# A decoder layer with mixture of experts on one core: the self-attention's output product in two steps, its last division in halves, and new orders of the loop

## The chip, the cores and the metric

The kernel runs on one core of one Trainium2 chip. The metric is the device time of one execution in microseconds (us); the median of the runs is given. The engines are named TensorE (PE; its weight loads are PEld), VectorE (DVE), ScalarE (ACT), GpSimd (POOL) and SyncE (SP, which only issues DMAs here).

## The reference

A decoder layer over x (8 sequences of 512 tokens, 256 wide) and a context of the same shape, in float32. Cut to what matters:

```python
x = layernorm(x + self_attention(x))         # 16 heads of 16, 4 key/value groups, not masked
x = layernorm(x + cross_attention(x, ctx))   # 16 heads of 64, causal mask, scores / 8
x = layernorm(x + experts(x))                # 64 experts, top 8, capacity 128, and a shared expert

def self_attention(x):
    q, k, v = x @ Wq + bq, x @ Wk + bk, x @ Wv + bv
    attn = softmax(einsum('bghnd,bhsd->bghns', q, k) / 4)
    out = einsum('bghns,bhsd->bghnd', attn, v)     # to (b, n, 256)
    return out @ Wo + bo
```

## The kernel before, in words

The work is done a sequence at a time, in stages that overlap two sequences. The first stage does the self-attention of sequence 0. A loop of seven passes follows: pass b does the cross-attention, the gate and the shared expert of sequence b, and beside them the self-attention of sequence b + 1. The last stage does what is left for sequence 7, then come the experts over all tokens, then the last norm.

Each engine has its own instruction queue, written as a list of events. For the loop the lists are tables written out by hand: `LOOP_TENSOR`, `LOOP_SCALAR` and `LOOP_VECTOR`, a word for each event, and `LAST_*` for the last stage. The first stage's lists come from `first_stage` and `self_attention_timeline`. An engine's `part` function turns an event into instructions, or into nothing where that engine has no branch for it. Semaphores tie the engines together, so an order changes no result, only who waits.

The events that matter here:

- `k1`, `q1`, `v1`: keys, queries and values of self-attention. `V2:n` (0 to 7): an eighth of the values of cross-attention for the next sequence, two matmul calls of 512 columns (L872, four records), emptied by ScalarE or, for n = 1 and 3, VectorE.
- `M:g,i` (group g 0 to 3, i 0 to 7): scores of self-attention, from which VectorE takes row maxima (L1372, two per event). `NT:g` turns the maxima of a group; ScalarE copies them, and SP puts them beside the queries (`place_maxima`). `X:g,i`: the scores again, turned, less the maximum, and ScalarE's exponential (L1182, two per event). `PV1:g,k`: times the values, into the PSUM tile `T` (L939). `E1:g`: ScalarE copies the group to `zT` (L1185), the sum of the exponentials being one of its rows.
- `RS:g`: the division of group g. TensorE spreads the row of sums over the rows of the head with one matmul (L946). VectorE takes the reciprocal of that bank into `rwide` (L1378), releases the bank, and multiplies `zT` by it (L1381). `rwide` is one buffer, so a division waits for the one before it (`z_divided`).
- `o1:0`, `o1:1`: the output product, two tiles of 128 tokens each. It sums over the four groups, so it needs all divisions; VectorE adds it to the residual and takes the statistics of the norm (L1396, L1268). `ln1`, `norm1` and `x1T` follow (aggregate, normalise, turn), with `K2:0` and `K2:1` beside them.
- `Q2`, `K2`, `S2`, `R2`, `T2`, `PV2`, `o2h`, `o2`, `ln2`, `norm2`, `x2T`: cross-attention; per step n of 32 the scores (S2), VectorE's maximum, ScalarE's exponential, VectorE's division (R2), the transposes (T2) and their copy. `gate`, `rank`, `ug`, `uu`, `down`: gate and shared expert.

Two kinds of PSUM banks bound the order. All small uses (`G_USES`) take turns on the two banks of `G`, in the order of TensorE's list: a use writes the bank of the use two before it and waits until that one has been released (function `bank`):

```python
g = at.g[use, n]
need = {g % 2: g - 2}
...
pe.wait_ge(g_done[parity], 1 + at.half_g + k // 2 + 1)
```

M, X and S2 (`S_USES`) take turns on two slots of `S` in the same way. So moving an event in TensorE's table also changes which bank each later event gets.

The line that holds the output product back:

```python
pe.wait_ge(z_divided, KV1 * (at.after + 1))
```

Of the kernel before, what the change touches and what calls it, by code (L numbers as in the profile page):

```python
# [122 lines left out]
def first_stage(engine):  # L123
    t = HEAD + [("V2", n) for n in range(4)]
    t += self_attention_timeline(0, {AHEAD - 1: [("V2", n) for n in range(4, 8)]}, {})
    return t + first_norm(engine, [("K2", 0), ("K2", 1)])
# [5 lines left out]
    S2:8 T2:6 q1:0 T2:7 S2:9 Q2:3 T2:8 S2:10 PV2:1 S2:11 S2:12 T2:9 q1:1 T2:10 K2:4 S2:13 T2:11 Q2:4 T2:12 S2:14
    S2:15 PV2:2 k1:0 S2:16 S2:17 T2:13 K2:5 T2:14 Q2:5 T2:15 S2:18 S2:19 PV2:3 S2:20 T2:16 v1:0 T2:17 K2:6 T2:18
    S2:21 Q2:6 T2:19 S2:22 S2:23 T2:20 PV2:4 T2:21 K2:7 T2:22 S2:24 S2:25 T2:23 Q2:7 T2:24 S2:26 S2:27 PV2:5 T2:25
    S2:28 T2:26 S2:29 S2:30 T2:27 S2:31 T2:28 M:0,0 T2:29 T2:30 PV2:6 T2:31 M:0,1 M:0,2 PV2:7 M:0,3 M:0,4 o2h:0 o2:0
    M:0,5 o2h:1 M:0,6 M:0,7 o2:1 M:1,0 ln2:0 M:1,1 NT:0 V2:0 V2:1 X:0,0 M:1,2 x2T:0 M:1,3 V2:2 M:1,4 x2T:1 X:0,1
    M:1,5 M:1,6 M:1,7 gate:0 NT:1 X:0,2 X:0,3 ug:0 PV1:0,0 X:0,4 PV1:0,1 X:0,5 M:2,0 M:2,1 uu:0 X:0,6 M:2,2 ug:1
    M:2,3 X:0,7 uu:1 rank:0 X:1,0 M:2,4 M:2,5 X:1,1 ug:2 PV1:0,2 PV1:0,3 M:2,6 X:1,2 V2:3 X:1,3 M:2,7 PV1:1,0 X:1,4
    M:3,0 uu:2 X:1,5 M:3,1 PV1:1,1 X:1,6 NT:2 M:3,2 ug:3 X:1,7 M:3,3 uu:3 X:2,0 M:3,4 PV1:1,2 M:3,5 RS:0 X:2,1
    PV1:1,3 M:3,6 X:2,2 V2:4 X:2,3 M:3,7 down:0 X:2,4 X:2,5 PV1:2,0 NT:3 V2:5 PV1:2,1 PV1:2,2 X:2,6 X:2,7 down:1  # L140
# [1418 lines left out]
```

## Time and profile before

| | us |
|---|---|
| median of 3 runs | 2137.22 |
| range of the runs | 2137.08 to 2152.95 |
| the profiled execution | 2140.31 |
| its span in the trace | 2138.4 |

The profile is of one execution. Its times count from the start of the span. A duration on TensorE covers the matmul from its start to its modelled end, so neighbours overlap; a float32 matmul call shows as two records.
### The profile page before, as it was taken

The page shows a single profiled execution, that of the slowest core. Times are in us where ns is not written, and L with a number is a line of the kernel's source. Part 1 is how long each engine was busy: PE and PEld are TensorE (multiplying, and loading weights), DVE is VectorE, ACT ScalarE, POOL GpSimd, SP SyncE. Part 2 cuts the span into 40 slices and gives each one's busy share as a digit, 9 for nine tenths or more (in the row PEclk, how much of TensorE's full clock was granted, in tenths as well). Part 3 has the DMA queues.
Part 4 walks back from the last instruction along what each step waited for, and adds up shares of the span by engine and source line. Part 5 has one row for each costly group of instructions (what it writes and reads, how often), then busy time and mean ns, then how long its engine had stood idle before and what let it go on. Part 6 is the DMA issues. An engine that isn't in the chain of part 4 may idle for free. (4 is left out here: it accounts for less than half of the span.)

```text
span 2138.4 us, 32706 instructions
## 1 busy us (share of the span) xinstructions
PE 1857.2 (87%) x10400; PEld 1037.7 (49%) x10400; DVE 1283.1 (60%) x2778; ACT 987.5 (46%) x2353; POOL 464.5 (22%) x432
## 2 busy tenths in 40 slices
...
GB/s 158 40 116 276 101 45 74 36 58 10 100 33 63 7 109 21 66 16 76 55 55 26 49 73 39 51 21 89 41 60 1 110 16 45 72 168 292 227 116 316
DMA packets 74741, 177.86 MB, mean 83 GB/s; under 512 B 15072, under 2 KB 32736, under 8 KB 73920
## 3 DMA queue, kind: packets, MB, share of 16 engines
...
## 5 line engine op out<-in xcount | busy, mean ns | idle before, releaser
L1372 DVE TENSOR_REDUCE negmax<-S 128x1 f32<-128x512 f32 x512 | 323.1, 683 | 169.8 <-PE S L915 161.6
L1182 ACT ACTIVATE pT<-S 128x512 f32<-128x512 f32 x512 | 272.2, 601 | 221.3 <-PE S L929 220.0
L789 POOL DMA_INDIRECT slots<-x2s,rows x256 | 247.5, 967 | 328.4 <-DVE rows L1340 252.7
L1137 ACT ACTIVATE probs<-S,negmax 128x128 f32<-128x128 f32 (+3 forms) x512 | 265.7, 527 | 85.4 <-DVE negmax L1252 73.9
L1252 DVE TENSOR_REDUCE negmax<-S 128x2 f32<-128x256 f32 (+3 forms) x256 | 208.7, 820 | 69.5 <-PE S L1002 67.9
L766 POOL TENSOR_SCALAR varps<-mv 128x4 f32<-128x4 f32 x16 | 3.7, 229 | 1052.7 <-DVE mv L1274 1052.7
L1012 PE MATMUL T<-ident,probs 128*128 128x128 f32 x1280 | 190.3, 279 | 18.3 <-DVE probs L1261 13.5
L872 PE MATMUL G<-wo,zT 128*128 128x256 f32 x768 | 177.5, 389 | 25.4 <-DVE zT L1381 18.6
L529 ACT COPY pT<-T 128x512 f32<-128x512 f32 (+2 forms) x192 | 153.8, 801 | 83.5 <-PE T L1012 82.0
L1012 PEld LDWEIGHTS T<-ident,probs 128*128 128x128 f32 x1280 | 141.6, 141 | 102.2 <-issue 54.8
L1261 DVE TENSOR_SCALAR probs<-probs,rrow 128x128 f32<-128x128 f32 (+3 forms) x512 | 184.7, 403 | 9.1
L1002 PE MATMUL S<-k2s,parts 64*128 64x128 f32 (+3 forms) x1536 | 178.8, 341 | 0.0
L872 PEld LDWEIGHTS G<-wo,zT 128*128 128x128 f32 x768 | 146.3, 194 | 58.7 <-DVEq L1380 24.4
L1020 PE MATMUL G<-pT,v2s 128*64 128x512 f32 (+3 forms) x1024 | 155.1, 446 | 4.2 <-ACT pT L529 4.2
L939 PE MATMUL T<-pT,v1s 128*32 128x512 f32 x1024 | 142.2, 647 | 1.0 <-ACT pT L1182 1.0
L872 PE MATMUL G<-xT,supw 128*128 128x512 f32 x256 | 137.9, 669 | 3.8 <-ACT gtmp L1198 3.8
L1378 DVE RECIPROCAL probs<-G 128x512 f32<-128x512 f32 x32 | 107.4, 3355 | 44.6 <-PE G L946 43.9
L872 PE MATMUL G<-x1T,cross_w 128*128 128x512 f32 x256 | 123.7, 611 | 6.8 <-ACT x1T L1125 6.7
L872 PE MATMUL G<-cross_w,cT 128*128 128x512 f32 x256 | 124.8, 619 | 0.4
L872 PE MATMUL G<-cT,cross_w 128*128 128x512 f32 x256 | 119.2, 593 | 0.0
L1002 PEld LDWEIGHTS S<-k2s,parts 64*128 64x128 f32 x1536 | 117.8, 187 | 2.0
L1020 PEld LDWEIGHTS G<-pT,v2s 128*64 128x64 f32 x1024 | 68.7, 138 | 93.2 <-issue 76.2
...
## 6 DMA issues: line engine op xcount, KB each, us to landing
...
```

The costliest lines, as they stand in the source:

```text
L529: copy(pT[:, u % 2, :, 0:nk, qt * P:(qt + 1) * P], T[:, :, 0:nk * P].rearrange("p j (k n) -> p j k n", k=nk)).then_inc(pt_ready, 1)
L789: pool.indirect_dma_start(out=slots, out_offset=bass.IndirectOffsetOnAxis(ap=rows[:, t * TOPK + j:t * TOPK + j + 1], axis=0), in_=x2s[:, t ...
L872: last = nc.tensor.matmul(dst, a, m, start=(i == 0), stop=(i == n - 1))
L939: i = nc.tensor.matmul(T[32 * h:32 * h + 32, g % 2, :], v1s[:, kt, g, :], p1[:, kt, h, :], start=(kt == 0), stop=(kt == NT - 1), skip_grou ...
L1002: i = nc.tensor.matmul(banks[j][:, 0:w], parts[rows, u % 2, qpart, qt * P:(qt + 1) * P], k2s[rows, u % 2, kpart, 0:w], start=False, stop=( ...
L1012: i = nc.tensor.transpose(T[:, j, kt * P:(kt + 1) * P], probs[:, n % 3, j, kt * P:(kt + 1) * P], ident[:])
L1020: i = nc.tensor.matmul(dst[64 * j:64 * j + 64, kt * P:SEQ], v2s[:, kt, h * HD2:(h + 1) * HD2], pT[:, n % 2, j, kt, kt * P:SEQ], start=(kt ...
L1137: nc.scalar.activation(probs[:, n % 3, j, 0:w], s_slot(at, "S2", n)[:, j, 0:w], ACT.Exp, bias=negmax[:, n % 4, j:j + 1], accum_out=rowsum[ ...
L1182: nc.scalar.activation(p1[:, i // 2, 2 * (i % 2) + j, :], s_slot(at, "X", n)[:, j, :], ACT.Exp).then_inc(s_sem(at, "X", n, j), 1)
L1252: nc.vector.tensor_reduce(negmax[:, n % 4, :], s_slot(at, "S2", n)[:, :, 0:w], AX_X, ALU.max, negate=True).then_inc(nm_ready, 1)
L1261: i = nc.vector.tensor_scalar(probs[:, n % 3, j, 0:w], probs[:, n % 3, j, 0:w], rrow[:, n % 4, j:j + 1], None, ALU.mult)
L1372: nc.vector.tensor_reduce(negmax1[:, g % 2, j, i % 2, i // 2:i // 2 + 1], s_slot(at, "M", n)[:, j, :], AX_X, ALU.max, negate=True).then_in ...
```

## The change

1. The output product is begun early. `o1:n` first waits for three divisions only and multiplies groups 0 to 2 for its two tiles, then waits for the part of the last division that it needs and adds group 3.
2. The last division goes in halves of 256 tokens: reciprocal and multiplication of the first half, then of the second; the bank of `RS:3` is released after the second multiplication has been issued. A stage then counts five divisions (`DIVISIONS`).
3. In the first stage `V2:3` to `V2:7` no longer stand in two blocks but behind M 1, M 4, M 7, X 3 and X 9.
4. In SP's queue the small loads for cross-attention move behind the maxima of group 0 and the key weights, the halves of the mask behind the maxima of group 1 and the query weights.
5. The three tables of the loop have new orders; the counts of events are the same. In VectorE's tables `x1T` and `x2T` are added, for which VectorE has no branch.

```diff
 def first_stage(engine):
-    t = HEAD + [("V2", n) for n in range(4)]
-    t += self_attention_timeline(0, {AHEAD - 1: [("V2", n) for n in range(4, 8)]}, {})
+    t = HEAD + [("V2", n) for n in range(3)]
+    t += self_attention_timeline(0, {1: [("V2", 3)], 4: [("V2", 4)], 7: [("V2", 5)]}, {3: [("V2", 6)], 9: [("V2", 7)]})
...
 LOOP_TENSOR = """
...
-    X:3,0 PV1:2,3 X:3,1 X:3,2 V2:6 RS:1 X:3,3 X:3,4 PV1:3,0 X:3,5 RS:2 X:3,6 X:3,7 PV1:3,1 PV1:3,2 PV1:3,3 RS:3 V2:7
-    o1:0 o1:1 ln1:0 K2:0 K2:1
+    PV1:2,2 PV1:2,3 X:3,2 X:3,3 V2:6 RS:1 X:3,4 RS:2 X:3,5 X:3,6 PV1:3,0 X:3,7 PV1:3,1 PV1:3,2 PV1:3,3 V2:7 RS:3
+    o1:0 o1:1 K2:0 ln1:0 K2:1
...
+        DIVISIONS = KV1 + 1
...
-            load_cross_small()
-            load_mask_halves()
             for g, (dst, src) in enumerate(((wk2, WK), (wq2, WQ), (wo2[:], WO))):
                 place_maxima(FIRST, g)
                 sp.dma_start(dst, src).then_inc(w_cross, 16)
+                if g == 0:
+                    load_cross_small()
+                if g == 1:
+                    load_mask_halves()
...
                 elif kind == "o1":
                     if n == 0:
                         pe.wait_ge(w_cross, 16 * W_CROSS)
-                    pe.wait_ge(z_divided, KV1 * (at.after + 1))
+                    pe.wait_ge(z_divided, DIVISIONS * at.after + KV1 - 1)
                     dst = bank(at, "o1", n)
                     for t in range(2):
-                        tt = 2 * n + t
-                        i = product(dst[:, t * D:(t + 1) * D], [zT[:, u, tt * P:(tt + 1) * P] for u in range(KV1)],
-                                    [wo1[:, u, :] for u in range(KV1)])
+                        for u in range(KV1 - 1):
+                            nc.tensor.matmul(dst[:, t * D:(t + 1) * D], zT[:, u, (2 * n + t) * P:(2 * n + t + 1) * P], wo1[:, u, :],
+                                             start=(t == 0 and u == 0), stop=False, skip_group_check=True)
+                    pe.wait_ge(z_divided, DIVISIONS * at.after + KV1 + n)
+                    for t in range(2):
+                        i = nc.tensor.matmul(dst[:, t * D:(t + 1) * D], zT[:, KV1 - 1, (2 * n + t) * P:(2 * n + t + 1) * P],
+                                             wo1[:, KV1 - 1, :], start=False, stop=True, skip_group_check=True)
                     i.then_inc(g_ready, 1)
...
                 elif kind == "RS":
                     g_written(v, at, "RS", n)
                     if n >= 1:
-                        v.wait_ge(z_divided, at.after * KV1 + n)
-                    nc.vector.reciprocal(rwide, g_bank(at, "RS", n)).then_inc(rsum1_done, 1)
-                    v.wait_ge(rsum1_done, at.after * KV1 + n + 1)
-                    v.sem_inc(g_sem(at, "RS", n), 1)
-                    nc.vector.tensor_tensor(zT[:, n, :], rwide, zT[:, n, :], ALU.mult).then_inc(z_divided, 1)
+                        v.wait_ge(z_divided, DIVISIONS * at.after + n)
+                    if n < KV1 - 1:
...
+                    else:
+                        for half in range(2):
+                            cols = slice(half * 256, (half + 1) * 256)
+                            nc.vector.reciprocal(rwide[:, cols], g_bank(at, "RS", n)[:, cols]).then_inc(rsum1_done, 1)
+                            v.wait_ge(rsum1_done, DIVISIONS * at.after + n + half + 1)
+                            nc.vector.tensor_tensor(zT[:, n, cols], rwide[:, cols], zT[:, n, cols], ALU.mult).then_inc(z_divided, 1)
+                        v.sem_inc(g_sem(at, "RS", n), 1)
```

How the orders move the instructions, at three places. In these lists a row is a run of equal instructions of one engine, with its line, the tile it writes and those it reads; the line numbers of the changed kernel are a few higher. REGISTER_ALU and ISA rows are waits and counts.

The first stage on TensorE: `G<-cross_w,cT` is V2 (x2 is one event), `S<-k1st,q1st` is M (x2 is one event). Before:

```order
L872 MATMUL G<-wv,xT 128x64 x8
L872 MATMUL G<-cross_w,cT 128x512 x8
L915 MATMUL S<-k1st,q1st 128x512 x20
L922 MATMUL G<-ident,negmax 16x128
L915 MATMUL S<-k1st,q1st 128x512 x4
L872 MATMUL G<-cross_w,cT 128x512 x8
L915 MATMUL S<-k1st,q1st 128x512 x2
```

After:

```order
L876 MATMUL G<-wv,xT 128x64 x8
L876 MATMUL G<-cross_w,cT 128x512 x6
L919 MATMUL S<-k1st,q1st 128x512 x4
L876 MATMUL G<-cross_w,cT 128x512 x2
L919 MATMUL S<-k1st,q1st 128x512 x6
L876 MATMUL G<-cross_w,cT 128x512 x2
L919 MATMUL S<-k1st,q1st 128x512 x6
L876 MATMUL G<-cross_w,cT 128x512 x2
L919 MATMUL S<-k1st,q1st 128x512 x4
L926 MATMUL G<-ident,negmax 16x128
L919 MATMUL S<-k1st,q1st 128x512 x6
```

Four V products stood ahead of the first M and four behind the twelfth; now three stand ahead, and one each behind the second, fifth and eighth M.

The middle of a pass on TensorE, up to the first product of the shared expert's second layer: `G<-zT,sum_of_head` is RS:0, `G<-cross_w,cT` is V2:4, `G<-sdownw,zT` is down:0. Before:

```order
L946 MATMUL G<-zT,sum_of_head 128x512
L929 MATMUL S<-parts,k1st 128x512 x2
L939 MATMUL T<-pT,v1s 32x512 x4
L878 REGISTER_ALU
L915 MATMUL S<-k1st,parts 128x512 x2
L929 MATMUL S<-parts,k1st 128x512 x2
L860 REGISTER_ALU
L872 MATMUL G<-cross_w,cT 128x512 x2
L878 REGISTER_ALU
L929 MATMUL S<-parts,k1st 128x512 x2
L915 MATMUL S<-k1st,parts 128x512 x2
L872 MATMUL G<-sdownw,zT 128x256 x8
```

After:

```order
L876 MATMUL G<-cross_w,cT 128x512 x2
L882 REGISTER_ALU
L919 MATMUL S<-k1st,parts 128x512 x2
L933 MATMUL S<-parts,k1st 128x512 x2
L949 ISA
L864 REGISTER_ALU
L950 MATMUL G<-zT,sum_of_head 128x512
L943 MATMUL T<-pT,v1s 32x512 x4
L882 REGISTER_ALU
L933 MATMUL S<-parts,k1st 128x512 x2
L919 MATMUL S<-k1st,parts 128x512 x2
L876 MATMUL G<-sdownw,zT 128x256 x8
```

V2:4 stood between RS:0 and down:0, which therefore wrote RS:0's bank. Now RS:0 is the use just before down:0, and V2:4 (some rows above these) the one before that.

The end of a pass on TensorE: `T<-pT,v1s` is PV1, `G<-zT,sum_of_head` is RS:3, `G<-cross_w,cT` is V2:7, `G<-wo,zT` is the output product. Before:

```order
L939 MATMUL T<-pT,v1s 32x512 x8
L491 REGISTER_ALU
L939 MATMUL T<-pT,v1s 32x512 x4
L945 REGISTER_ALU
L860 REGISTER_ALU
L946 MATMUL G<-zT,sum_of_head 128x512
L872 MATMUL G<-cross_w,cT 128x512 x2
L950 REGISTER_ALU
L860 REGISTER_ALU
L872 MATMUL G<-wo,zT 128x256 x16
```

After:

```order
L864 REGISTER_ALU
L876 MATMUL G<-cross_w,cT 128x512 x2
L949 REGISTER_ALU
L950 MATMUL G<-zT,sum_of_head 128x512
L954 ISA
L864 REGISTER_ALU
L958 MATMUL G<-wo,zT 128x256 x6
L960 REGISTER_ALU
L962 MATMUL G<-wo,zT 128x256 x2
L958 MATMUL G<-wo,zT 128x256 x6
L960 REGISTER_ALU
L962 MATMUL G<-wo,zT 128x256 x2
```

V2:7 moved from behind RS:3 to ahead of it, and the one run of 16 calls became 6, 2, 6 and 2, with a wait ahead of each 2.

The same place on VectorE: the reciprocal into `rwide` (a part of `probs`) and the multiplication of `zT`. Before:

```order
L1378 RECIPROCAL probs<-G 128x512
L1379 REGISTER_ALU
L1381 TENSOR_TENSOR zT<-probs,zT 128x512
L1393 REGISTER_ALU
L456 REGISTER_ALU
L1396 TENSOR_TENSOR x1s<-G,x1s 128x512
```

After:

```order
L1394 RECIPROCAL probs<-G 128x256
L1395 REGISTER_ALU
L1396 TENSOR_TENSOR zT<-probs,zT 128x256
L1394 RECIPROCAL probs<-G 128x256
L1395 REGISTER_ALU
L1396 TENSOR_TENSOR zT<-probs,zT 128x256
L1409 REGISTER_ALU
L456 REGISTER_ALU
L1412 TENSOR_TENSOR x1s<-G,x1s 128x512
```

One division of 512 columns became two of 256.

## Rows read from the trace of the kernel before

**Rows 1.** The page, top: span, then busy time and share of each engine.
```profile
span 2138.4 us, 32706 instructions
PE 1857.2 (87%) x10400; PEld 1037.7 (49%) x10400; DVE 1283.1 (60%) x2778; ACT 987.5 (46%) x2353; POOL 464.5 (22%) x432
```

**Rows 2.** Table by stretches: stretch, length, busy (records) by engine, clock, DMA share.
```profile
29.77:83.00 53.23, 50.76 (x134) 19.33 (x134) 30.09 (x48) 16.23 (x31) 0.00 (x0) 0.56 0.23 70
599.60:827.30 227.70, 213.15 (x1213) 114.82 (x1214) 147.31 (x305) 117.07 (x276) 40.48 (x39) 0.99 0.17 52
```

**Rows 3.** TensorE's waits, whole span: us in total, times, longest.
```profile
PE G L872 <- DVE zT L1381: 18.6, 7, 2.7
PE G L872 <- DVEq L1380: 13.8, 7, 2.0
PE G L946 <- ACT zT L1185: 6.1, 8, 0.8
```

**Rows 4.** Timeline, TensorE, a later pass's end: start, length, line, records, [idle <- releaser].
```profile
581.67 1.12 PE L946 MATMUL G<-zT,sum_of_head 128*128 128x512 f32 x2 [0.77 <-ACT zT L1185]
582.63 1.88 PE L872 MATMUL G<-cross_w,cT 128*128 128x512 f32 x4
587.17 7.17 PE L872 MATMUL G<-wo,zT 128*128 128x256 f32 x32 [2.66 <-DVE zT L1381]
594.17 3.60 PE L872 MATMUL G<-cT,cross_w 128*128 128x512 f32 x8
```

**Rows 5.** Timeline, VectorE, end of the first pass.
```profile
353.83 0.69 DVE L1381 TENSOR_TENSOR zT<-probs,zT 128x512 f32<-128x512 f32 x1 [0.15 <-DVE probs L1378]
354.79 3.36 DVE L1378 RECIPROCAL probs<-G 128x512 f32<-128x512 f32 x1 [0.27 <-PE G L946]
358.30 0.69 DVE L1381 TENSOR_TENSOR zT<-probs,zT 128x512 f32<-128x512 f32 x1 [0.15 <-DVE probs L1378]
```

**Rows 6.** Timeline, TensorE, first pass: ahead of down:0, down:0, o1.
```profile
325.30 0.39 PE L915 MATMUL S<-k1st,parts 48*128 48x512 f32 x2
327.66 3.69 PE L872 MATMUL G<-sdownw,zT 128*128 128x256 f32 x16 [1.97 <-DVEq L1380]
359.13 8.86 PE L872 MATMUL G<-wo,zT 128*128 128x256 f32 x32 [2.66 <-DVE zT L1381]
```

**Rows 7.** Timeline, VectorE, first pass, RS:0.
```profile
324.11 3.35 DVE L1378 RECIPROCAL probs<-G 128x512 f32<-128x512 f32 x1
```

**Rows 8.** Timeline, TensorE, end of the first stage: RS:3, o1, K2.
```profile
124.57 1.13 PE L946 MATMUL G<-zT,sum_of_head 128*128 128x512 f32 x2 [0.69 <-ACT zT L1185]
130.04 9.48 PE L872 MATMUL G<-wo,zT 128*128 128x256 f32 x32 [4.35 <-issue]
139.37 3.60 PE L872 MATMUL G<-cT,cross_w 128*128 128x512 f32 x8
```

**Rows 9.** Table by stretches: o1 in the first stage, o1 in a later pass.
```profile
129.00:132.00 3.00, 1.96 (x5) 1.63 (x6) 0.79 (x2) 0.00 (x0) 0.00 (x0) 0.50 0.02 5
587.00:595.00 8.00, 7.83 (x34) 6.57 (x35) 2.10 (x5) 0.00 (x0) 0.00 (x0) 1.00 0.00 0
```

**Rows 10.** Timeline, VectorE, two short operations of the gate.
```profile
283.51 0.18 DVE L1303 RECIPROCAL gtmp<-gsum 128x4 f32<-128x4 f32 x1
283.84 0.42 DVE L1304 TENSOR_TENSOR probs<-probs,gtmp 128x256 f32<-128x256 f32 x1
```

**Rows 11.** Timeline, TensorE, first stage: V block, two PV1 products.
```profile
43.47 10.09 PE L872 MATMUL G<-cross_w,cT 128*128 128x512 f32 x16
70.06 1.94 PE L939 MATMUL T<-pT,v1s 128*32 128x512 f32 x8
75.25 1.93 PE L939 MATMUL T<-pT,v1s 128*32 128x512 f32 x8
```

**Rows 12.** Timeline, VectorE, first stage: maxima of the first M products.
```profile
30.64 14.44 DVE L1372 TENSOR_REDUCE negmax<-S 128x1 f32<-128x512 f32 x24 [7.28 <-PE S L915]
```

**Rows 13.** Timeline, SP's queue, first stage: the first maxima sent out.
```profile
45.12 1.52 SPq L602 DMA_DIRECT2D q1st<-negrow  x2
```

More of the change, by code:

```diff
@@ L132 @@
[L132 to L140, printed above, removed]
-    X:3,0 PV1:2,3 X:3,1 X:3,2 V2:6 RS:1 X:3,3 X:3,4 PV1:3,0 X:3,5 RS:2 X:3,6 X:3,7 PV1:3,1 PV1:3,2 PV1:3,3 RS:3 V2:7
@@ new lines @@
+    M:0,5 M:0,6 o2:0 o2h:1 M:0,7 o2:1 NT:0 M:1,0 M:1,1 V2:0 ln2:0 V2:1 X:0,0 M:1,2 x2T:0 M:1,3 V2:2 M:1,4 x2T:1
+    X:0,1 M:1,5 M:1,6 M:1,7 gate:0 PV1:0,0 X:0,2 X:0,3 X:0,4 NT:1 ug:0 X:0,5 PV1:0,1 X:0,6 M:2,0 M:2,1 uu:0 M:2,2
+    M:2,3 ug:1 X:0,7 uu:1 M:2,4 X:1,0 rank:0 ug:2 X:1,1 M:2,5 PV1:0,2 PV1:0,3 X:1,2 M:2,6 V2:3 M:2,7 X:1,3 PV1:1,0
+    M:3,0 X:1,4 uu:2 X:1,5 M:3,1 PV1:1,1 X:1,6 NT:2 M:3,2 ug:3 X:1,7 M:3,3 uu:3 M:3,4 X:2,0 PV1:1,2 M:3,5 X:2,1 V2:4
+    M:3,6 X:2,2 RS:0 PV1:1,3 X:2,3 M:3,7 down:0 PV1:2,0 X:2,4 X:2,5 NT:3 V2:5 X:2,6 X:2,7 PV1:2,1 down:1 X:3,0 X:3,1
@@ L148 @@
-    T2:21 K2:7 T2:22 S2:24 T2:23 S2:25 Q2:7 S2:26 T2:25 S2:27 S2:28 T2:26 S2:29 T2:27 S2:30 T2:29 S2:31 T2:30 PV2:5
-    T2:31 PV2:6 PV2:7 NT:0 V2:0 X:0,0 x2T:0 V2:2 x2T:1 X:0,1 gate:0 X:0,2 X:0,3 NT:1 ug:0 X:0,4 X:0,5 X:0,6 ug:1
-    X:0,7 X:1,0 ug:2 X:1,1 X:1,2 X:1,3 X:1,4 X:1,5 E1:0 NT:2 X:1,6 X:1,7 ug:3 X:2,0 X:2,1 X:2,2 V2:4 X:2,3 E1:1
-    X:2,4 X:2,5 V2:5 NT:3 X:2,6 X:2,7 X:3,0 X:3,1 X:3,2 E1:2 V2:6 X:3,3 X:3,4 X:3,5 X:3,6 X:3,7 E1:3 V2:7 K2:0 K2:1
+    x1T:0 x1T:1 Q2:0 Q2:1 S2:0 S2:1 S2:2 T2:1 S2:3 T2:2 K2:2 S2:4 T2:3 S2:5 Q2:2 S2:6 PV2:0 T2:5 S2:7 K2:3 S2:8 T2:6
@@ L152 @@
+    NT:3 X:2,5 X:2,6 X:2,7 E1:1 V2:5 X:3,0 X:3,1 E1:2 X:3,2 X:3,3 V2:6 X:3,4 X:3,5 X:3,6 X:3,7 E1:3 V2:7 K2:0 K2:1
 """
 LOOP_VECTOR = """
[L154 to L157 removed]
@@ L158 @@
-    S2:28 R2:27 S2:29 S2:30 R2:28 R2:29 T2:28 S2:31 R2:30 M:0,0 R2:31 M:0,1 M:0,2 M:0,3 M:0,4 M:0,5 o2:0 M:0,6 M:0,7
-    o2:1 ln2:0 M:1,0 M:1,1 norm2:0 V2:1 M:1,2 M:1,3 M:1,4 M:1,5 M:1,6 M:1,7 gate:0 M:2,0 M:2,1 ug:0 uu:0 M:2,2 ug:1
-    M:2,3 uu:1 M:2,4 rank:0 M:2,5 M:2,6 ug:2 M:2,7 V2:3 M:3,0 uu:2 M:3,1 M:3,2 M:3,3 ug:3 M:3,4 M:3,5 uu:3 M:3,6
-    RS:0 M:3,7 down:0 down:1 RS:1 RS:2 RS:3 o1:0 o1:1 ln1:0 K2:0 norm1:0 K2:1
+    Q2:0 S2:0 S2:1 R2:0 S2:2 Q2:1 R2:1 T2:0 S2:3 x1T:0 R2:2 R2:3 S2:4 S2:5 K2:2 R2:4 S2:6 R2:5 Q2:2 T2:4 S2:7 R2:6
```

41 lines of the change are left out of this document (27 added, 14 removed).

## The prediction

> **What bounds the kernel now.** I read four views, in this order. First the page: the span is 2138.4 us and TensorE is busy for 87% of it, VectorE for 60%, ScalarE for 46% [rows 1]. Next a table by stretches. The stage's loop runs seven times, and one pass takes 227.7 us, of which TensorE is busy 213.15 [rows 2]: TensorE's queue sets the pace, and a pass can give back at most the 14.55 us in which it stands still. VectorE (147.31) and ScalarE (117.07) matter only where TensorE waits for them. The first stage is another matter: between 29.77 and 83 us TensorE was granted 0.56 of its clock [rows 2]. Third, the list of what TensorE waited for [rows 3]. Two of its lines have exactly one entry for each pass: 18.6 us in seven times for VectorE's last division (`zT`), and 13.8 us in seven times for VectorE's queue; ScalarE's copy of the last heads adds 6.1 us in eight times. Fourth, the timeline around each of these.
>
> At the end of a pass [rows 4]: TensorE idles 0.77 us until ScalarE has copied group 3's heads, sums them over the head (RS:3, 581.67), runs V2:7 (1.88 us), idles 2.66 us until the division is done, and runs all 32 records of o1:0 and o1:1 in 7.17 us (0.224 us each). K2:0 begins at 594.17. On VectorE the same place reads [rows 5]: the multiplication of RS:2 starts at 353.83 and takes 0.69, the reciprocal of RS:3 starts at 354.79 and takes 3.36, its multiplication starts at 358.30 and takes 0.69. So a division is 3.36 + 0.15 + 0.69 = 4.2 us, and RS:3 finds VectorE just free.
>
> In the middle of a pass TensorE waits 1.97 us at down:0 [rows 6]. The down product writes the bank that RS:0 used two uses earlier, and VectorE frees it only after its reciprocal, which starts at 324.11 and ends at 327.46 [rows 7]; down:0 starts at 327.66.
>
> **The sum is made against the profiled execution** (2140.3 us with what lies around its span); the median of the runs shown is 3.1 us lower, and I take that off at the end.
>
> **Part 1, down:0.** In the new order V2:4 stands ahead of RS:0, so down:0 takes V2:4's bank, which ScalarE empties while RS:0 is still ahead; RS:0's bank goes to NT:3, three products later, and down:0 alone covers more than the 3.35 us of the reciprocal. VectorE's own queue is unchanged there (RS:0, M:3,7, down:0): it is free of RS:0 about 4.2 us after the sum, while down:0 keeps TensorE busy 3.7 us after 1.8 us of other products, so the S slot of M:3,7 is free when X:2,5 asks for it. Seven times 1.97 = **-13.8 us**.
>
> **Part 2, the tail of a pass.** Let T be the start of RS:3's reciprocal. Before: TensorE began RS:3 at 581.67, the sum took 1.12, so T is 582.83 (354.79 in the pass of rows 5), and K2:0 begins at 594.17, T + 11.3 [rows 4].
> After: V2:7 now stands ahead of RS:3. It fills the 0.77 us of idleness, and the other 1.88 - 0.77 = 1.1 us push T back. From T: a reciprocal of 256 columns is not in the trace. Its nearest rows are 3.36 us for 512 [rows 5] and 0.18 us for 4 [rows 10]; so it lies between 1.68 (half) and 3.36, and the straight line through both gives 0.18 + 252 x 0.00626 = 1.76. That is the row to go by, since 508 of the 512 columns carry all but 0.18 us. A multiplication of 256 columns took 0.42 [rows 10]. First half out: T + 1.76 + 0.15 + 0.42 = T + 2.3. Meanwhile TensorE runs the 12 records of o1:0 that need only groups 0 to 2 (12 x 0.224 = 2.7 us, T + 2.7); the division of RS:2 that they need was out 0.27 us ahead of T. The last 4 records (0.9) end at T + 3.6. o1:1 writes the bank of RS:3, freed behind the second reciprocal and multiplication's issue: T + 2.3 + 1.76 + 0.15 = T + 4.2 (T + 4.6 if the release waits for the multiplication's end). Its 16 records end at T + 7.8 (8.2). The wait after o1:0 is new, but only 0.6 us, and nothing but o1:1 is queued behind it. VectorE is free of the halves at T + 4.6, so the residual of o1:0 starts 1 us later than its product; that is no loss, since o1:1's residual, at T + 7.8, is what the norm waits for. Two halves cost VectorE 2 x 2.33 = 4.7 instead of 4.2 us.
> So 11.3 - 7.8 = 3.5 gained, 1.1 given: 2.4 us a pass, seven times = **-17.0 us**. If the release is the late one, 14; if a half reciprocal costs what a whole one does (first half at T + 3.9, release at T + 7.4, end at T + 11.0), nothing is left but the 1.1 us lost, +5 to +8.
> In the first pass o1 took 8.86 us, not 7.17 [rows 6]; without a long gap ahead of it, it has no reason to start at the lower clock: **-1.7**.
>
> **Part 3, the tail of the first stage.** There nothing stood between RS:3 and o1: TensorE idled 4.35 us, then needed 9.48 for the 32 records, with K2:0 at 139.37 [rows 8]. T is 125.7 (124.57 + 1.13), so before is T + 13.6, after T + 7.8: **-5.8 us**. Two clock readings bear on this [rows 9]: behind the 4.35 us gap the granted clock is 0.50 (1.2 GHz), behind the 2.66 us gaps of the later passes 1.00 (2.4 GHz). "TensorE: Matmul & The Clock Gate" of the Trainium skill (Why this matters for your kernels) says the same in general: matmul bursts parted by idle gaps fall back to the low rate. By that rule alone the smaller gaps after the change stay at full rate everywhere; were the first stage to run its o1 at the low level still, part 3 would give some 3 us less.
>
> **Part 4, the V products of the first stage.** Before, V2:4 to V2:7 stand in one block, 10.09 us, between the first twelve M products and the rest [rows 11], while VectorE, whose 24 maxima take 14.44 us (1.2 a product) [rows 12], has nothing to do. Now V2:3 to V2:5 go between the M products, V2:6 and V2:7 behind X 3 and X 9. Two ends. At the full clock a V product takes 1.88 [rows 4] and VectorE's two buffered M products (2.4 us) cover it: block gone (-10.1), two products in the X part (+3.8), about -6. At the low clock one takes up to 3.8, of which VectorE's buffer leaves 1.2 to 2 uncovered, three times, and the two in the X part cost 3.6 each, for there TensorE is nearly solid (5.2 us from one PV1 to the next, 5.19 at 70.06 and 75.25 [rows 11]): -10.1 + 5 + 7.2 = +2, up to +4 with V2:3, which once ran while queries were still on their way. The stretch's clock was 0.56 [rows 2], so the upper end is the nearer; against it stands that V work raises activity. I take **0**, ends -6 and +4.
> The small loads that SP now sends after the first maxima cost nothing: those maxima went out at 45.12 [rows 13], 8.4 us ahead of the X products at 53.5, behind the block [rows 11]. But X begins about 5 us earlier if M goes well, and without the move it would wait; it is a condition of the lower end.
>
> **Part 5, everything else in the loop.** Many events trade places with a neighbour, and no instruction is added. Of the 14.55 us of idleness of a pass, parts 1 and 2 leave 9.2: these orders can give at most that, and could add as much. The x1T and x2T entries in VectorE's lists issue nothing, as VectorE has no branch for them; so the last stage and the experts are unchanged. I take **0**, with 1 us a pass either way (7 us) for the likeliest case.
>
> **Sum:** 13.8 + 17.0 + 1.7 + 5.8 = 38.3. 2140.3 - 38.3 = 2102.0; less 3.1, **2099 us**, -1.8%. Own range 2088 to 2112.
>
> **Rivals.**
> A, *the wait at down:0 comes back*: X:2,5, NT:3 or V2:5 stands there instead, because VectorE's queue still holds 4.2 us of division in front of M:3,7. For it: VectorE is as late as before. Against: 3.7 us of down:0 lie ahead. Only 24.5 us remain: 2113.
> B, *the early products do not start early*: o1:0 begins only with the second half's release at T + 4.2. Then both products end at T + 11.4, as before, V2:7's 1.1 us is lost seven times, and down:0 gives 13.8: -6, 2131. For it: the two G banks alternate, and one wrong parity does this. Against: in the new order o1:0 gets V2:7's bank, and ScalarE has nothing else to do there.
> C, *the first stage speeds up*: spread V products keep the clock at its upper level in the X part. There a pair of M and X with PV1 takes 5.2 us at 0.50; VectorE's four maxima take 2.4 us (24 in 14.44 [rows 12]) and with their handoffs about 3.1 by my estimate, so nine such rounds would lose 2.1 us each, 19 us: 2080. Against: that TensorE was nearly solid at 0.50 there and stayed low. The same page (Part 1: The HAM clock gate) has sustained activity release the clock; by that rule a solid TensorE ought to have been released already between 57 and 83 us, and the 0.56 speaks against counting on it.
> D, *slower*: pairs traded in the cross attention and the gate make TensorE stand in front of a bank or a T2 whose releaser is queued behind something long on VectorE, as down:0 stood behind RS:0. One such place costs what that one cost, 1.97 us a pass [rows 6]; it decides from 5.5 us a pass (38.3 / 7), three places. Four are 7.9 us: 7 x 7.9 - 38.3 = +17, 2154. For it: the S2, R2 and T2 events stand in other orders on three engines at a dozen places. Against it: VectorE is busy 65% of a pass, so its queue is rarely that full.
>
> **Chances.** Forecast 0.60; A 0.14; B 0.11; C 0.09; D 0.06. A measurement of this kernel tells about 1% (21 us) from no change; the bound is 2116. Faster by more: 0.60 + 0.09 + most of A (0.11) = 0.80; within: B, the rest of A and a little of D, 0.15; slower 0.05. The range of 8 in 10 takes in A whole and comes near C: 2078 to 2122.
>
> **What would show it.** Right: no wait at down:0 for VectorE's queue; o1 records starting within 0.2 us of RS:3's end, a pause of 0.5 to 1 us ahead of o1:1, K2:0 7.8 us after the first half's reciprocal starts; a half reciprocal of 1.76 us; a pass of 223.3 us instead of 227.7. Wrong: a half reciprocal over 2.5 us, o1 starting 4 us after RS:3, a pass of 227 us or more, or a first stage (o1 at 130.04 before) that moved by more than 6 us.

## The result and the profile after

| | before | after |
|---|---|---|
| median of 4 runs each, us | 2139.91 | 2084.07 |
| range of the runs | 2137.08 to 2152.95 | 2075.75 to 2091.13 |
| the profiled execution, its span | 2140.31, 2138.4 | 2091.13, 2089.2 |

The ratio is 0.973, 95% interval 0.9684 to 0.9776: 2.7% faster. Forecast were 2099 us and 1.8%. One of the ten runs of experiment 1 below (2141.96 us) fell in a slower state of the chip: its median counts it, its ratio does not. The time lies in the range (2078 to 2122), below the likeliest case's own range (2088 to 2112).

The page's top, after; TensorE is busy 10 us less than in [rows 1] and stands still 39 us less:

```profile
span 2089.2 us, 32778 instructions
PE 1847.1 (88%) x10400; PEld 1035.1 (50%) x10400; DVE 1280.0 (61%) x2794; ACT 982.6 (47%) x2353; POOL 466.5 (22%) x432
```

The waits of TensorE (us in total, times, longest). Of [rows 3], the seven waits for the division `zT` (18.6 us) and the seven at down:0 (13.8 us) are gone; the wait of RS:3 for ScalarE is left once, in the first stage. The halves' new wait comes eight times, and one at V2:0 behind o2:1 seven times:

```profile
PE G L958 <- DVEq L1397: 4.9, 8, 0.7
PE G L876 <- DVEq L1414: 1.1, 7, 0.2
PE G L950 <- ACT zT L1193: 0.7, 1, 0.7
```

TensorE at the end of a later pass, beside [rows 4] (RS:3, then twelve and four records of o1:0, twelve and four of o1:1, then K2:0):

```profile
782.65 1.02 PE L950 MATMUL G<-zT,sum_of_head 128*128 128x512 f32 x2
783.51 2.84 PE L958 MATMUL G<-wo,zT 128*128 128x256 f32 x12
786.18 1.03 PE L962 MATMUL G<-wo,zT 128*128 128x256 f32 x4
787.80 2.83 PE L958 MATMUL G<-wo,zT 128*128 128x256 f32 x12 [0.60 <-DVEq L1397]
790.47 1.03 PE L962 MATMUL G<-wo,zT 128*128 128x256 f32 x4
791.33 3.60 PE L876 MATMUL G<-cT,cross_w 128*128 128x512 f32 x8
```

VectorE at the same place, beside [rows 5]:

```profile
782.45 0.69 DVE L1390 TENSOR_TENSOR zT<-probs,zT 128x512 f32<-128x512 f32 x1 [0.15 <-DVE probs L1387]
783.71 1.76 DVE L1394 RECIPROCAL probs<-G 128x256 f32<-128x256 f32 x1 [0.56 <-PE G L950]
785.50 0.42 DVE L1396 TENSOR_TENSOR zT<-probs,zT 128x256 f32<-128x256 f32 x1
785.84 1.75 DVE L1394 RECIPROCAL probs<-G 128x256 f32<-128x256 f32 x1
787.63 0.42 DVE L1396 TENSOR_TENSOR zT<-probs,zT 128x256 f32<-128x256 f32 x1
```

T, the start of RS:3's first reciprocal, is 783.71. o1:0 starts with the end of RS:3 (T - 0.2) and runs without a pause; TensorE then waits 0.60 us ahead of o1:1, and K2:0 starts at 791.33 = T + 7.62. These three numbers are the same within 0.1 us at all eight places. Before it was T + 11.34, in the first pass T + 13.03, in the first stage T + 13.64 [rows 4, 6, 8].

The middle of a pass on TensorE, beside [rows 6]. RS:0 stands at 1188.79, M:3,7's two records at 1191.18, and down:0 follows at 1191.51 with no wait:

```profile
1188.79 1.12 PE L950 MATMUL G<-zT,sum_of_head 128*128 128x512 f32 x2
1189.84 1.06 PE L943 MATMUL T<-pT,v1s 128*32 128x512 f32 x8
1190.84 0.50 PE L933 MATMUL S<-parts,k1st 49*128 49x512 f32 x2
1191.18 0.40 PE L919 MATMUL S<-k1st,parts 48*128 48x512 f32 x2
1191.51 3.72 PE L876 MATMUL G<-sdownw,zT 128*128 128x256 f32 x16
```

**Where the 49.2 us between the two profiled spans lie.** I mark each boundary by the first x1T record. Before, they start at 145.38, 373.24, 599.60, 824.66, 1053.42, 1278.65, 1503.83 and 1729.05; after, at 136.29, 355.15, 573.20, 796.75, 1014.47, 1232.22, 1450.49 and 1673.94. So the first stage gave 9.1 us, the seven passes 46.0 (6.6 each), and the unchanged end 5.9 back (409.4 before, 415.3 after; in the twelve traces of changed kernels below and here it is 407.6 to 415.3). The same boundaries correct the prediction: the stretch of 227.70 us in [rows 2] was not a pass but one pass and 2.64 us of the next. Two real passes before:

```profile
599.60:824.66 225.06, 211.48 (x1204) 113.69 (x1205) 146.78 (x305) 115.99 (x274) 38.20 (x38) 0.98 0.17 50
1053.42:1278.65 225.23, 211.66 (x1204) 113.64 (x1205) 147.09 (x305) 116.04 (x274) 38.18 (x38) 0.98 0.17 50
```

And one after:

```profile
1014.47:1232.22 217.75, 209.75 (x1204) 114.11 (x1205) 146.18 (x307) 115.25 (x274) 38.51 (x38) 0.98 0.18 52
```

TensorE's idleness fell from 13.6 to 8.0 us a pass.

**Two kinds of passes.** All have the same instructions, yet after, five take 217.7 to 218.9 us and two 223.5. The difference is the clock: in the long ones it is at 0.50 (1.2 GHz) for 13.7 us around 132 to 146 us into the pass (the window below, 705.20 to 719.20), in the others it is at 1.00 there. Shorter stretches at 0.50, 3.4 to 6.8 us a pass in all, stand in each of the seven, near 1 to 8 and 94 to 98 us:

```profile
705.20:719.20 14.00, 13.74 (x46) 6.43 (x45) 6.44 (x27) 6.16 (x19) 0.00 (x0) 0.51 0.01 2
```

### The profile page after: what moved, and what is told of

Same layout as the page of the kernel before. It is cut to its first block and busy times, and to the rows that moved or that the text cites. A ratio compares the mean times of both kernels' runs of the same rounds, so it can differ in the third digit from the quotient of the medians.

```text
span 2089.2 us, 32778 instructions
## 1 busy us (share of the span) xinstructions
PE 1847.1 (88%) x10400; PEld 1035.1 (50%) x10400; DVE 1280.0 (61%) x2794; ACT 982.6 (47%) x2353; POOL 466.5 (22%) x432
## 5 line engine op out<-in xcount | busy, mean ns | idle before, releaser
L1380 DVE TENSOR_REDUCE negmax<-S 128x1 f32<-128x512 f32 x512 | 323.1, 683 | 160.6 <-PE S L919 160.3
L1269 DVE TENSOR_SCALAR probs<-probs,rrow 128x128 f32<-128x128 f32 (+3 forms) x512 | 178.5, 391 | 9.1
L1028 PE MATMUL G<-pT,v2s 128*64 128x512 f32 (+3 forms) x1024 | 159.8, 456 | 5.9 <-ACT pT L531 5.9
L876 PE MATMUL G<-x1T,cross_w 128*128 128x512 f32 x256 | 135.5, 662 | 6.4 <-ACT x1T L1133 6.4
L876 PE MATMUL G<-xT,supw 128*128 128x512 f32 x256 | 129.9, 636 | 0.0
L876 PE MATMUL G<-wo,zT 128*128 128x256 f32 x512 | 116.2, 383 | 2.4 <-ACT zT L1135 2.4
L1387 DVE RECIPROCAL probs<-G 128x512 f32<-128x512 f32 x24 | 80.6, 3358 | 49.3 <-PE G L950 48.5
L876 PEld LDWEIGHTS G<-wo,zT 128*128 128x128 f32 x512 | 95.5, 190 | 21.8 <-issue 9.7
```

The costliest lines, as they stand in the source:

```text
L876: last = nc.tensor.matmul(dst, a, m, start=(i == 0), stop=(i == n - 1))
L1028: i = nc.tensor.matmul(dst[64 * j:64 * j + 64, kt * P:SEQ], v2s[:, kt, h * HD2:(h + 1) * HD2], pT[:, n % 2, j, kt, kt * P:SEQ], start=(kt ...
L1269: i = nc.vector.tensor_scalar(probs[:, n % 3, j, 0:w], probs[:, n % 3, j, 0:w], rrow[:, n % 4, j:j + 1], None, ALU.mult)
L1380: nc.vector.tensor_reduce(negmax1[:, g % 2, j, i % 2, i // 2:i // 2 + 1], s_slot(at, "M", n)[:, j, :], AX_X, ALU.max, negate=True).then_in ...
```

## The experiments

"Without low clock" is a pass whose records show the clock at 1.00 from end to end. Every kernel ran beside the kernel before on the same chip; "at one clock" is worked out at the table that ends this section.

**1. The code alone**: the early product and the halves, with the old tables, first stage and loads.

```diff
-LOOP_TENSOR, LOOP_SCALAR, LOOP_VECTOR, first_stage, SP's loads: after
+LOOP_TENSOR, LOOP_SCALAR, LOOP_VECTOR, first_stage, SP's loads: before
```

> The kernel before with only the early output product and the two halves; its first stage, its SP order and its three loop tables are the old ones. Theory (an early start needs a free bank): in the first stage o1:0 writes RS:2's bank and starts at once behind RS:3, -6 us there. In the loop V2:7 still stands between RS:3 and o1:0, so o1:0 gets RS:3's own bank and starts only about 4.2 us after the reciprocal does; K2:0 follows at T + 11.4, as before (11.3). Total -6 us, ratio 0.997. Rival (the early product pays wherever it stands): o1 starts behind V2:7 and K2:0 follows at T + 7.8, -3.5 us in each of seven passes too, -30 us, ratio 0.986.

Measured: 2119.69 us, ratio 0.9893 (0.986 to 0.9925). The old loop order gives o1:0 the bank of RS:3. TensorE, a pass without low clock:

```profile
798.82 1.12 PE L948 MATMUL G<-zT,sum_of_head 128*128 128x512 f32 x2 [0.77 <-ACT zT L1191]
799.78 1.88 PE L874 MATMUL G<-cross_w,cT 128*128 128x512 f32 x4
803.98 2.86 PE L956 MATMUL G<-wo,zT 128*128 128x256 f32 x12 [2.33 <-DVEq L1395]
```

o1:0 waits for the queue of VectorE, not for `zT`, starts at T + 4.0 in all seven passes, and K2:0 at T + 11.02 instead of 11.34. In the first stage, where nothing stands between RS:3 and o1, K2:0 is at T + 7.62. So the pass gains 0.33 us, and with the first stage's 6.0 the traces give 8.3 us; at one clock the runs give 9.5. The rest of the 21.7 us between the medians goes with the clock, 0.941 in the mean against 0.934 for the kernel before. Rival B's mechanism is real; the changed kernel avoids it by the place of one event.

**2. The code, and V2:7 ahead of RS:3.**

```diff
-PV1:3,3 RS:3 V2:7
+PV1:3,3 V2:7 RS:3
```

> The one before with one edit more: V2:7 ahead of RS:3 in TensorE's loop table. Theory: o1:0 now gets V2:7's bank and starts with the end of RS:3; K2:0 7.6 us after the reciprocal starts, RS:3 itself about 0.8 us later; 2.4 to 3.2 us a pass, with the first stage's 6 about -25 us, ratio 0.988. Rival (the halves are what pays, the bank is of no matter): the same time as with the old place of V2:7.

Measured: K2:0 at T + 7.62 in every pass. The passes without low clock are 219.26 (here) and 221.91 us (experiment 1): 2.65 less. Yet the median is 2122.81, ratio 0.9923 (0.9899 to 0.9946), not below experiment 1. In its profile four of the seven passes carry 13.7 us at 0.50, two 6.8 us and one none; experiment 1 had three passes with none. That profile is the fastest of the ten runs (2106.13). The ten have a mean clock of 0.930, those of experiment 1 0.941. The wait went, and a lower clock took the gain back; that the one brought on the other is not shown.

**3. The tables alone**, with the code, first stage and loads of before.

> The kernel before with only the three new loop tables; division, output product, first stage and SP are the old ones. Theory A (the tables gave the down:0 wait and, beyond the forecast, about 3.5 us a pass between gate and down:0, half of it a stretch at the lower clock that is gone): a pass loses 5.5 us up to down:0, and the tail gives back 1.1 us, since V2:7 now delays the last division: 217.8 + 3.8 + 1 = about 221.5 us a pass where the clock stays up, -25 to -28 us in all, ratio 0.988. Theory B (only the wait at down:0): -13.8 + 7 = -7 us, ratio 0.997.

Measured: 2123.02, ratio 0.993 (0.9904 to 0.9955); six passes of 221.8 to 224.9, one of 228.8. With V2:7 gone from behind RS:3, TensorE idles 4.38 us there, and o1 then runs at the lower clock:

```profile
576.84 1.02 PE L946 MATMUL G<-zT,sum_of_head 128*128 128x512 f32 x2
582.24 8.86 PE L872 MATMUL G<-wo,zT 128*128 128x256 f32 x32 [4.38 <-DVE zT L1381]
```

8.86 us instead of 7.17 in six of its loop passes, 9.56 in the first. The passes are still those of Theory A (221.5), and so is the time at one clock (-25.6, A: -25 to -28); the medians show 18 because the mean clock was 0.929. In the changed kernel the gap is 0.60 to 0.68 and o1 runs at 1.00, in the first stage too (its rows: o1 at 122.46 with 2.75 for twelve records). In the traces of this case o1 began at 0.50 at all eleven places with 4.35 to 4.38 us of idleness ahead of it. "TensorE: Matmul & The Clock Gate" of the Trainium skill (Why this matters for your kernels) says that idle gaps between bursts of matmuls bring the low clock back; those eleven places agree. A gap of 2.66 us gave both levels: o1 ran low in one of seven passes in the kernel before, in three of seven in experiment 4 and in all seven in experiment 5.

**4. The first stage and SP's loads alone.**

```diff
-first_stage, SP's loads: before
+first_stage, SP's loads: after
```

> The kernel before with only the spread V products of the first stage and the new order of SP's small loads. Theory: what the changed kernel's trace shows, RS:3 at 121.5 instead of 124.6, so -3 us, ratio 0.9985, and the X part at the upper clock for some 24 us around its middle. Rival (the clock there is chance): the X part falls differently in this run, anything from +3 to -15 us.

Measured: 2136.14, ratio 0.9974 (0.9945 to 1.0003): 5.5 us less in the means, not clear of noise. RS:3 of the first stage started at 118.14 instead of 124.57 and x1T at 138.28 instead of 145.38. That execution as a whole was no shorter (span 2138.1), for the unchanged end took 414.6 us instead of 409.4 and the seven passes 1.6 us more. From 60 to 84 us its clock was 0.97, where the kernel before had 0.50 (experiment 10 takes this up). Its loop is that of the kernel before, and it shows o1 low behind the same gap:

```profile
579.63 8.86 PE L874 MATMUL G<-wo,zT 128*128 128x256 f32 x32 [2.66 <-DVE zT L1383]
```

Three of its passes (223.8 to 224.0 us) had no other low stretch; less the 1.69 us of o1 that is 222.1 to 222.3 us, what a pass of the old loop takes at full clock.

**5. The wait of down:0 removed alone**, in the kernel before.

```diff
-M:3,5 RS:0 X:2,1 PV1:1,3 M:3,6 X:2,2 V2:4 X:2,3 M:3,7 down:0
+M:3,5 X:2,1 V2:4 M:3,6 X:2,2 RS:0 PV1:1,3 X:2,3 M:3,7 down:0
```

> The kernel before with one edit alone: in TensorE's table V2:4 stands ahead of RS:0 (M:3,5 X:2,1 V2:4 M:3,6 X:2,2 RS:0 PV1:1,3 X:2,3 M:3,7 down:0). Theory (part 1 of the prediction): the 1.97 us wait ahead of down:0 for VectorE's queue is gone in all seven passes and nothing stands in its place, so a pass at the same clock is 2.0 us shorter, 220.3 where no stretch is at the lower clock, and the time is 14 us less at the same mean clock, about 2123. Theory by the other experiment (one wait put back into the changed kernel cost 2.63 us a pass): 2.6 us a pass, 18 us, about 2119. Rival (the wait moves: M:3,7 or X:2,5 then waits for VectorE, which is as late as before): a new wait of 1 to 2 us within 5 us of down:0, and a pass within 0.5 us of before at the same clock.

Measured: 2125.77, ratio 0.9948 (0.9924 to 0.9972), at one clock 12.8 us less. `DVEq L1380` is no longer among the waits, the others are those of [rows 3]. Six passes are 221.8 to 222.4 and 224.9 us; in all, o1 ran at the lower clock (K2:0 at T + 12.9 to 13.0 instead of 11.34, up to 1.7 us). 221.8 - 1.7 = 220.1 at full clock, against 222.2 before (221.91 + 0.33 by experiment 1; 222.1 to 222.3 by experiment 4): 2.1 a pass. From the gate's product to down:0 it is 46.31 us, where experiment 1 has 48.37. M:3,7 did not take over the wait.

**6. The wait put back** into the changed kernel: TensorE's table has RS:0 where it stood before.

> The changed kernel with RS:0 and V2:4 back in their old places in TensorE's loop table, so that down:0 again writes RS:0's bank. Theory (the wait is worth what its row says): the wait of 1.97 us comes back in each pass and the pass grows from 217.7 to 219.7 us; 13.8 us in all, ratio to the kernel before about 0.980 instead of 0.973. Rival (a product in RS:0's shadow is worth more than its wait, since the trace shows 3.3 us less from rank to down:0): 221.0 us a pass, +23 us.

Measured: 2100.29, ratio 0.9823 (0.9771 to 0.9875). In passes with low clock at the same places, 220.38 against 217.75: 2.63, of which 2.33 lie between the rank product and down:0 (29.24 us against 26.91) and 0.3 ahead of the gate, where nothing was changed. TensorE ahead of down:0:

```profile
976.16 0.99 PE L919 MATMUL S<-k1st,parts 48*128 48x512 f32 x2 [0.74 <-ACT pT L1190]
977.62 1.75 PE L876 MATMUL G<-sdownw,zT 128*128 128x256 f32 x7 [0.48 <-DVEq L1389]
```

Part of the wait shows as one for ScalarE. With experiment 5: part 1 is 2.1 to 2.3 us a pass, 2.6 with all that differs.

**7. The last division whole again**, the early product kept.

```diff
-DIVISIONS = KV1 + 1
+DIVISIONS = KV1
...
-pe.wait_ge(z_divided, DIVISIONS * at.after + KV1 + n)
+pe.wait_ge(z_divided, DIVISIONS * at.after + KV1)
...
-if n < KV1 - 1:
+if n < KV1:
```

> The changed kernel with the last division whole again; the output product still begins early. Theory: the reciprocal takes 3.36 us, the multiplication 0.69, so the division is out at T + 4.2 and the bank at T + 3.5. o1:0's early 12 records end at T + 2.6, its last 4 wait to T + 4.3 and end at T + 5.2, and K2:0 follows at T + 8.8 instead of T + 7.6: +1.2 us a pass, +9 us with the first stage, ratio 0.977. Rival (the halves are the gain, since without them TensorE waits as before): K2:0 at T + 11, +27 us.

Measured: 2088.08, ratio 0.9759 (0.9718 to 0.98); K2:0 at T + 8.68, that is 1.06 later. TensorE; the wait now stands inside o1:0:

```profile
1229.08 1.13 PE L962 MATMUL G<-wo,zT 128*128 128x256 f32 x4 [1.62 <-DVE zT L1390]
```

So of the 3.72 us between T and K2:0 the halves give 1.06 when they come second, and the early groups with V2:7's new place 2.66.

**8. V2:7 behind o1:1**, so that it does not delay RS:3.

```diff
-PV1:3,3 V2:7 RS:3 o1:0 o1:1 K2:0
+PV1:3,3 RS:3 o1:0 o1:1 V2:7 K2:0
```

> The changed kernel with V2:7 behind o1:1 instead of ahead of RS:3. o1:0 then writes RS:2's bank, free since the reciprocal of RS:2, and V2:7 falls into the 1.82 us in which TensorE waits for the norm ahead of x1T. Theory: RS:3 starts 1.1 us earlier (0.77 us idle again), K2:0 is no longer the next event but x1T starts at the norm's end: 1.0 to 1.1 us a pass less, -7 us, ratio 0.970. Rival (the norm's chain runs through K2:0's low half on VectorE, which now comes 1.9 us later and pushes the normalisation): nothing gained or +1 us a pass.

Measured: 2089.88, ratio 0.9758 (0.9709 to 0.9807); at like clocks a pass is 1.1 to 1.6 us longer than after. VectorE shows why:

```profile
1223.23 3.36 DVE L1387 RECIPROCAL probs<-G 128x512 f32<-128x512 f32 x1
1226.74 0.69 DVE L1390 TENSOR_TENSOR zT<-probs,zT 128x512 f32<-128x512 f32 x1 [0.15 <-DVE probs L1387]
1227.54 1.76 DVE L1394 RECIPROCAL probs<-G 128x256 f32<-128x256 f32 x1
...
1239.46 0.75 DVE L1255 SCALAR_TENSOR_TENSOR k2s<-G,bkc,k2s 128x512 fp32r<-128x512 f32 x1 [2.04 <-ACT k2s L1179]
1240.13 1.37 DVE L1287 TENSOR_SCALAR x1s<-x1s,mv,rstd 128x256 f32<-128x256 f32 x4
```

RS:3's sum starts at 1225.96, but its reciprocal waits for the division of RS:2 until 1227.54: the earlier RS:3 finds VectorE still at work. Later the 2.04 us for ScalarE stand ahead of the norm (1240.13). The rival holds; V2:7 stands better ahead of RS:3.

**9. The tables' cross-attention part as before**, the rest changed.

> The changed kernel with the cross-attention part of the three loop tables (up to about T2:25) in the old order. Theory (the new orders of the cross part give about 0.9 us a pass beyond the forecast, those between gate and down:0 about 1.2): +6 us, a pass of 218.6 us at the same clock. Rival (the cross part gives nothing, what its stretch shows is only where the clock is low): the same passes of 215.5 us without and 217.7 us with a low stretch.

Measured: 2089.89, ratio 0.9771 (0.9725 to 0.9816). Its one pass without low clock took 215.88 us; the changed kernel's, in experiment 11, 215.83. By these two passes the orders of this part are worth nothing at the same clock.

**10. The first stage and SP's loads as before**, the rest changed.

> The changed kernel with the first stage's timeline and SyncE's order of loads as before (four V products at the head, four at one place behind, the cross-attention's small loads and mask halves ahead of the three weights); the tail code, the halves and the loop tables stay changed. Theory (spreading the V products and moving the loads is worth nothing by itself; what the first stage gained beyond its tail's 6 us came from where the clock fell): the first stage still ends with K2:0 7.6 us behind the start of RS:3's reciprocal, x1T of the first boundary starts within 3 us of 136.3, and the time is within 4 us of the changed kernel's, 2080 to 2088. Rival (the spreading itself lets the clock stay at 1.00 from 60 to 84 us and so gives 3.1 us there): x1T starts at 139 to 140, the clock of 60 to 84 us is 0.50 again with PV1 pairs 5.19 us apart, and the time is 2087 or more. A second rival (the loads): nothing in the first stage moves, but waits of the loop for its weights appear.

**11. The changed kernel again**, beside experiment 10.

> The changed kernel once more, beside the kernel before, for its own spread. Theory: seven passes of 218 or 223.5 us, by whether the clock falls at 132 to 141 us into the pass; one to three of the seven do, and the time is 2076 to 2091 with a ratio of 0.970 to 0.978. Rival (which passes fall is fixed by the code): the same two passes, the third and the seventh, are the long ones, and the first stage again has the clock at 1.00 from 60 to 84 us with x1T at 136.3 within 0.5 us.

Measured: 2085.49 us, ratio 0.9766 (0.9729 to 0.9803), and 2082.55 us, ratio 0.9751 (0.9718 to 0.9784), six runs each: the means differ by 3.5 us with a 95% interval of about 6 either way, so that difference alone is open. x1T came at 138.90 and 136.44. The stretch 60 to 84 us; experiment 10:

```profile
60.00:84.00 24.00, 22.58 (x71) 6.88 (x71) 11.61 (x18) 10.37 (x20) 0.00 (x0) 0.50 0.12 44
```

The changed kernel's first profile:

```profile
60.00:84.00 24.00, 18.45 (x92) 6.17 (x92) 17.07 (x23) 12.75 (x25) 0.00 (x0) 1.00 0.19 59
```

That is what the rival says: with the V products spread, the clock is up. Experiment 2, with the old first stage too, reads otherwise:

```profile
60.00:84.00 24.00, 18.55 (x94) 6.66 (x96) 19.25 (x26) 13.18 (x27) 0.21 (x1) 0.91 0.24 89
```

and its x1T came at 130.24, the earliest of all. So the old first stage can run at the upper clock; the other traces side with the rival. From 60 to 84 us the clock was 0.93 to 1.00 in all seven traces with the new first stage (4, 6 to 9, 11 and the first profile), and 0.50 to 0.51 in five of the six with the old one (the kernel before, 1, 3, 5, 10). Up to x1T the clock was low for 37.5 to 58.0 us in the seven and for 68.3 to 81.9 in the five. With the new tail, x1T came at 131.7 to 136.4 under the new first stage and at 138.69, 130.24 and 138.90 under the old one. The runs say the same of the mean clock: 0.939 against 0.934 in experiment 4, 0.936 against 0.931 from 10 to 11, 0.005 each time, with 95% intervals of 0.002 and 0.003. By the slope above the table below that is worth some 7.5 us, and at one clock the new first stage costs 2.2 us (experiment 4) and 4.5 us (experiment 11 beside 10). In the means 5.5 and 3.5 us of gain are left, neither of them clear of noise in itself. Whether the V products or SP's order of loads do it is open, for both were changed together, and so is why experiment 2 differs.

In experiment 11 the long passes were the first, fourth and fifth, not the third and seventh: which passes are long is not fixed by the code. Its second pass is the one without low clock (below, first row); experiment 1's third is the nearest to it before the new tables (second fence):

```profile
360.77:576.60 215.83, 207.04 (x1204) 112.86 (x1205) 147.76 (x307) 115.00 (x274) 38.55 (x38) 1.00 0.19 52
```

```profile
594.50:816.41 221.91, 208.28 (x1204) 113.09 (x1205) 146.60 (x307) 115.84 (x274) 38.10 (x38) 1.00 0.18 51
```

**All kernels at one clock.** Each run lists its span and mean clock. Within the runs of one kernel the span grows by 0.95 to 2.1 us for 0.001 of mean clock less; pooled, about 1.5. The last column moves every run by that slope to 0.935 and takes off the kernel before that ran on the same chip, treated alike; its 95% interval is about 2 to 4 us either way. It sets the clock aside, and so leaves out what a change does to it.

| kernel | runs | median | mean clock | at one clock |
|---|---|---|---|---|
| 1 code alone | 10 | 2119.69 | 0.941 | -9.5 |
| 2 and V2:7 | 10 | 2122.81 | 0.930 | -25.2 |
| 3 tables alone | 10 | 2123.02 | 0.929 | -25.6 |
| 4 first stage alone | 10 | 2136.14 | 0.939 | +2.2 |
| 5 down:0 alone | 10 | 2125.77 | 0.935 | -12.8 |
| 6 wait put back | 4 | 2100.29 | 0.936 | -38.1 |
| 7 whole division | 4 | 2088.08 | 0.940 | -46.0 |
| 8 V2:7 last | 4 | 2089.88 | 0.938 | -48.0 |
| 9 cross part old | 4 | 2089.89 | 0.936 | -49.9 |
| 10 first stage old | 6 | 2085.49 | 0.931 | -55.6 |
| 11 changed | 6 | 2082.55 | 0.936 | -51.1 |

The kernel before had 0.934 to 0.936 beside them, so its distance to the changed kernel is no matter of clock. Experiment 2's step over 1 is 15.7 us here, where 7 x 2.65 = 18.6 stood in the traces and nothing in the medians. No version has a lower median than the changed kernel. Experiment 10's -55.6 beside -51.1 is no exception: the column leaves out its lower clock.

## Why the prediction was right, and where not

- **Part 1, down:0: right.** Forecast 1.97 us a pass; 2.1 by experiment 5, 2.3 to 2.6 by 6. The queue reasoning held: M:3,7 and X:2,5 took nothing over, so rival A is out.
- **Part 2, the tail: mechanism right to 0.2 us, one term mis-sized.** The half reciprocal is 1.76 and 1.75 us (forecast 1.76), the pause 0.60 (0.6), K2:0 at T + 7.62 (7.8, with the early release: 787.80 for o1:1 is T + 4.09). The 1.1 us charged for V2:7 was too much: experiments 1 and 2 give 11.02 - 7.62 = 3.40 at the tail and 2.65 net, so it costs 0.75. V2:7 starts 1.82 us ahead of RS:3, not 1.88, for records overlap, and RS:3 started behind a busy TensorE takes 1.02 us instead of 1.12; these two are 0.16 of the 0.35, the rest is not assigned.
- **The cold o1 of the first pass: the number was right** (13.03 to 7.63, of which 1.69 are the clock). Its reason, the missing gap, fits, but the same 2.66 us had left the clock up in the six later passes; which passes run it low is not fixed (experiments 4 and 5).
- **Part 3: right.** Forecast 5.8, measured 13.64 - 7.62 = 6.0, and the clock stays at 1.00 in that profile. In experiments 1 and 11 the first 2 us of this o1 still ran at 0.50, with no gap ahead, and K2:0 came at T + 7.63 and 7.76. Rival B's price (2131) left this part out: experiment 1 has the lost bank in the loop and the first stage's 6 us all the same.
- **Part 4: the zero was too small by 3 to 6 us, as far as the runs can tell, and rival C named the mechanism that they show.** In the profile the part moved by 3.1 us, in the means of the runs by 3.5 and 5.5 (experiments 10 and 4), each with zero in or near its interval. At one clock the new first stage costs 2 to 4.5 us, the upper end of the prediction's own working; the clock, which C had named, pays for it. From 60 to 84 us the X part ran at full clock, with PV1 products 3.53 us apart instead of the 5.19 of [rows 11]. It did not bring 19 us, for the clock was low at 48 to 60, 84 to 100 and 108 to 118.

```profile
63.03 1.06 PE L943 MATMUL T<-pT,v1s 128*32 128x512 f32 x8
66.56 1.07 PE L943 MATMUL T<-pT,v1s 128*32 128x512 f32 x8
70.09 1.06 PE L943 MATMUL T<-pT,v1s 128*32 128x512 f32 x8
```

- **Part 5, "everything else: 0, with 1 us a pass either way": this step failed.** At full clock a pass fell from 222.2 to 215.8, 6.4 us; parts 1 and 2 foretold 4.4. The overrun of 2.0 a pass is 14 us over seven. In the passes without low clock it divides like this: 0.35 is V2:7's charge and 0.2 the tail's T + 7.8; 0.1 is part 1 (2.06 between the gate and down:0 by experiment 5); 1.0 more lies between the gate and down:0, where 48.37 us became 45.30, 3.07 less; and 0.3 lies between down:0 and the end of the pass, for no named reason. Of the 1.0, the first shared-expert product behind the gate has the largest share: experiment 1 waits 0.92 us for the gate's bank (`gtmp`), ScalarE's to empty, plus 0.44 and 0.45 for `pT`; after, with PV1:0,0 and X:0,4 now ahead of that product, there are 0.73 and 0.38 for `pT`. That is 0.7 us; some 0.6 a pass stay unassigned. I had read the list of waits by its largest lines and passed over this one of the kernel before, which is gone after:

```profile
PE G L872 <- ACT gtmp L1198: 3.8, 7, 0.9
```

Experiment 9 clears the cross-attention orders. Rival D found nothing but the 0.2 us at V2:0.
- **The pass itself** was read off a wrong stretch: 225.1 to 228.8, not 227.7, and 13.6 us of idleness, not 14.55. Its forecast was a difference of 4.4 us; measured are 226.2 to 219.7 in the mean, 6.6.
- **The sum.** 38.3 us foretold; 49.2 between the profiles: 9.1 of the first stage (5.8 foretold), 46.0 of the passes (32.5 foretold, with the cold o1), less 5.9 in code that is unchanged. The medians are 55.8 apart.

What stays open: why the clock falls in some passes and not in others, and what in the first stage's change moves it there.
